# A mixture-of-experts down product with tokens held as 128 and 64 and a paired stationary operand

### What is the reference?

```python
T, E, M, H, C = 4096, 64, 352, 512, 192
buf = zeros((E * C, H)).at[slot].set(x[tok]).reshape(E, C, H)
g = einsum('ech,emh->ecm', buf, Wg)
u = einsum('ech,emh->ecm', buf, Wu)
out = einsum('ecm,ehm->ech', silu(g) * u, Wd).reshape(E * C, H)
y = sum(out[slot].reshape(T, K, H) * topk_w[..., None], axis=1)
```

### What does the change do?

The 192 tokens are held as tiles of 128 and 64. For the tile of 64, the low part and a second copy of the high part of the hidden activations stand side by side as 128 stationary columns, so that one matmul with the high down weights forms low x high in PSUM partitions 0 to 63 and high x high in 64 to 127, and one matmul of 64 columns adds high x low to the first 64: two matmuls for each hidden block in place of three. ScalarE makes the second copy (`hidden_again`) and copies one half of the bank to SBUF (`tail_out`), and VectorE adds the halves (`out_tail`). The gather, the transposes, the index table and the store follow the new tiles; the store is two DMAs.

```diff
-        h_hi, h_lo = sb("h_hi", [P, 2, MC, CAPACITY], F32R), sb("h_lo", [P, 2, MC, CAPACITY], F32R)
-        out_rows = sb("out_rows", [ROWS, 2, 2, D])
+        h = sb("h", [P, 2, MC, 2 * CAPACITY + ROWS[1]], F32R)
+        HI, LO, AGAIN = slice(0, CAPACITY), slice(CAPACITY, 2 * CAPACITY), slice(2 * CAPACITY, 2 * CAPACITY + ROWS[1])
+        out_rows = sb("out_rows", [P, 2, 2, D])
+        tail_low = sb("tail_low", [ROWS[1], D])
...
+            def store(x, place):
+                for t in range(2):
+                    sp.dma_start(out_of[x][AT[t], :], out_rows[0:ROWS[t], place, t, :]).then_inc(stored[place], 16)
...
-                    need(pe, out_s, 2 * e + (t - 3))
-                    r = slice(t * ROWS, (t + 1) * ROWS)
+                        pe.wait_ge(again_s, e)
+                    need(pe, (out_s, out_tail_s)[t], e - 1)
                     for m in range(MC):
-                        last = mm3(dn_ps[t][0:ROWS, :], h_hi[:, o, m, r], h_lo[:, o, m, r], dn_hi[:, o, m, :],
-                                   dn_lo[:, o, m, :], m == 0, m == MC - 1)
+                        hi = h[:, o, m, AT[t]]
+                        w_hi, w_lo = dn_hi[:, o, m, :], dn_lo[:, o, m, :]
+                        if t == 0:
+                            last = mm3(dn_ps[t][:], hi, h[:, o, m, CAPACITY:CAPACITY + P], w_hi, w_lo, m == 0, m == MC - 1)
+                        else:
+                            whole, part = dn_ps[t][:], dn_ps[t][0:ROWS[t], :]
+                            if m < MC - 1:
+                                pe.matmul(whole, h[:, o, m, CAPACITY + P:], w_hi, start=m == 0, stop=False)
+                                pe.matmul(part, hi, w_lo, start=False, stop=False)
+                            else:
+                                pe.matmul(part, hi, w_lo, start=False, stop=False)
+                                last = pe.matmul(whole, h[:, o, m, CAPACITY + P:], w_hi, start=False, stop=True)
                     last.then_inc(dn_done, 1)
...
+                def hidden_again():
+                    act.wait_ge(hid_s, MC * (e + 1))
+                    act.copy(h[:, par, :, AGAIN], hid[:, :, P:CAPACITY]).then_inc(again_s, 1)
...
-                def copy_out(x, t, place, turns):
-
-                    if t == 0:
-                        need(act, stored[place], 16 * turns)
-                    act.wait_ge(dn_done, 2 * x + (t + 1))
-                    act.copy(out_rows[:, place, t, :], dn_ps[t][0:ROWS, :]).then_inc(out_s, 1)
+                def copy_out(x, place, turns):
+
+                    need(act, stored[place], 32 * turns)
+                    act.wait_ge(dn_done, 2 * x + 1)
+                    act.copy(out_rows[:, place, 0, :], dn_ps[0][:]).then_inc(out_s, 1)
+
+                def tail_out(x):
+
+                    act.wait_ge(dn_done, 2 * x + 2)
+                    need(act, out_tail_s, x)
+                    act.copy(tail_low[:], dn_ps[1][ROWS[1]:P, :]).then_inc(tail_s, 1)
...
                 if at_least(e, 2):
-                    copy_out(e - 2, 1, par, half - 1)
+                    tail_out(e - 2)
...
                     hidden_hi(1)
                     hidden_hi(2)
+                    hidden_again()
...
+                def out_tail(x, place, turns):
+
+                    need(v, stored[place], 32 * turns)
+                    v.wait_ge(tail_s, x + 1)
+                    v.tensor_tensor(out_rows[0:ROWS[1], place, 1, :], dn_ps[1][0:ROWS[1], :], tail_low[:],
+                                    ALU.add).then_inc(out_tail_s, 1)
...
                 if ahead:
                     rows_lo(1)
+                if at_least(e, 2):
+                    out_tail(e - 2, par, half - 1)
                 if mid:
                     hidden_lo(0)
                     hidden(2)
```

More of the change, by code:

```diff
@@ L1181, in phase_b @@
     M = d["m"]
-    ROWS = CAPACITY // 2
+    ROWS = (P, CAPACITY - P)
+    AT = (slice(0, P), slice(P, CAPACITY))
+    assert 2 * ROWS[1] == P
     MC = -(-M // P)
@@ L1199, in phase_b @@
         ident = sb("b_ident", [P, P])
[L1200 to L1203, removed]
+        table_i, table_f = sb("table_i", [E, CAPACITY], I32), sb("table_f", [E, CAPACITY])
+        idxT = sb("idxT", [P, E, 2], I32)
+        idx_now = sb("idx_now", [P, 2, 2], I32)
+        rows = sb("rows", [P, 2, 2, D])
         gu_raw, dn_raw = sb("gu_raw", [P, 2, GU]), sb("dn_raw", [P, 2, DN])
@@ L1230, in phase_b @@
         h_hi_s, h_lo_s = sem("b_hidden_hi_done"), sem("b_hidden_lo_done")
+        idx_clear, again_s = sem("b_index_cleared"), sem("b_hidden_tail_copied")
         dn_done, out_s = sem("b_down_product_done"), sem("b_out_copied")
+        tail_s, out_tail_s = sem("b_tail_low_copied"), sem("b_out_tail_summed")
         def pipeline(eng, body):
@@ L1266, in _ @@
         def _(sp):
-            sp.dma_start(table_i[:], d["table"].rearrange("(k r) o -> k (r o)", r=ROWS)).then_inc(setup_in, 16)
+            sp.dma_start(table_i[:], d["table"].rearrange("(e s) o -> e (s o)", s=CAPACITY)).then_inc(setup_in, 16)
             sp.dma_start(ident[:], d["consts"][:, 0:P]).then_inc(setup_in, 16)
-            out_of = d["eo"].rearrange("(e t r) n -> e r t n", t=2, r=ROWS)
+            out_of = d["eo"].rearrange("(e s) n -> e s n", s=CAPACITY)
+            def store(x, place):
+                for t in range(2):
+                    sp.dma_start(out_of[x][AT[t], :], out_rows[0:ROWS[t], place, t, :]).then_inc(stored[place], 16)
             def body(e, par, half):
@@ L1285, in body @@
                 if at_least(e, 3):
-                    sp.wait_ge(out_s, 2 * (e - 2))
-                    sp.dma_start(out_of[e - 3], out_rows[:, 1 - par, :, :]).then_inc(stored[1 - par], 16)
+                    sp.wait_ge(out_s, e - 2)
+                    sp.wait_ge(out_tail_s, e - 2)
+                    store(e - 3, 1 - par)
             pipeline(sp, body)
@@ L1293, in _ @@
             for last in (E - 2, E - 1):
-                sp.wait_ge(out_s, 2 * (last + 1))
-                sp.dma_start(out_of[last], out_rows[:, last % 2, :, :]).then_inc(stored[last % 2], 16)
+                sp.wait_ge(out_s, last + 1)
+                sp.wait_ge(out_tail_s, last + 1)
+                store(last, last % 2)
             for n in range(2):
-                sp.wait_ge(stored[n], 16 * (E // 2))
+                sp.wait_ge(stored[n], 32 * (E // 2))
         @block.tensor
@@ L1308, in _ @@
             pe.wait_ge(idx_f_s, 1)
-            pe.transpose(bT_ps[0][0:ROWS, 0:P], table_f[:], ident[:]).then_inc(idx_turned, 1)
+            for t in range(2):
+                last = pe.transpose(bT_ps[t][0:ROWS[t], 0:E], table_f[:, AT[t]], ident[0:E, 0:E])
+            last.then_inc(idx_turned, 1)
             def body(e, par, half):
@@ L1322, in turn_rows @@
                             c = (2 * n + k) * P
-                            last = pe.transpose(bT_ps[n][:, k * CAPACITY + t * ROWS:k * CAPACITY + (t + 1) * ROWS],
-                                                rows[:, nxt, t, c:c + P], ident[0:ROWS, 0:ROWS])
+                            last = pe.transpose(bT_ps[n][:, k * CAPACITY + AT[t].start:k * CAPACITY + AT[t].stop],
+                                                rows[0:ROWS[t], nxt, t, c:c + P], ident[0:ROWS[t], 0:ROWS[t]])
                     last.then_inc(turned, 1)
@@ L1407, in hidden_hi @@
                     act.wait_ge(hid_s, MC * e + (m + 1))
-                    act.copy(h_hi[:, par, m, :], hid[:, m, :]).then_inc(h_hi_s, 1)
+                    act.copy(h[:, par, m, HI], hid[:, m, :]).then_inc(h_hi_s, 1)
+                def hidden_again():
+                    act.wait_ge(hid_s, MC * (e + 1))
+                    act.copy(h[:, par, :, AGAIN], hid[:, :, P:CAPACITY]).then_inc(again_s, 1)
                 def weights_hi(g):
@@ L1417, in down_hi @@
                     act.copy(dn_hi[:, par, :, :].rearrange("p m n -> p (m n)"), dn_raw[:, par, :]).then_inc(dn_hi_s, 1)
-                def copy_out(x, t, place, turns):
-                    if t == 0:
-                        need(act, stored[place], 16 * turns)
-                    act.wait_ge(dn_done, 2 * x + (t + 1))
-                    act.copy(out_rows[:, place, t, :], dn_ps[t][0:ROWS, :]).then_inc(out_s, 1)
+                def copy_out(x, place, turns):
[6 more added lines that the diff above has]
+                    act.copy(tail_low[:], dn_ps[1][ROWS[1]:P, :]).then_inc(tail_s, 1)
                 if at_least(e, 2):
-                    copy_out(e - 2, 0, par, half - 1)
+                    copy_out(e - 2, par, half - 1)
                 weights_hi(0)
@@ L1452, in body @@
                     hidden_hi(2)
+                    hidden_again()
                 if not at_most(e, E - 1):
-                    copy_out(e - 1, 0, 1 - par, half + par - 1)
-                    copy_out(e - 1, 1, 1 - par, half + par - 1)
+                    copy_out(e - 1, 1 - par, half + par - 1)
+                    tail_out(e - 1)
             pipeline(act, body)
@@ L1460, in _ @@
         def _(v):
```

(16 more changed lines are left out.)

### What did one profiled run look like?

One profiled execution on the slowest core, in us unless ns is written; L12 is line 12 of the kernel. 1 busy time (PEld: TensorE's weight loads), 2 busy tenths in 40 slices (PEclk: granted clock), 3 DMA queues, 4 the chain that ended last, 5 costly groups with the idle time before them and its releaser, 6 DMA issues. The chain is left out here.

```text
span 2129.6 us, 39237 instructions
## 1 busy us (share of the span) xinstructions
PE 1951.7 (92%) x13074; PEld 1664.2 (78%) x13074; DVE 1490.3 (70%) x2883; ACT 1253.4 (59%) x2431; POOL 987.2 (46%) x975
## 2 busy tenths in 40 slices
PE   3899999999998999619999999999999989999998
PEld 2677788777777777518989888888989868887877
DVE  3477777777777777426787877787777855665655
ACT  3567767777776777306777777777777731121111
POOL 2357777777776777541111111111111045555553
PEclk9899999999999999758999999999999989999999
DMA  4011111111111110017767676767767665655654
GB/s 151 31 50 51 49 49 49 49 49 49 49 59 40 49 59 32 29 61 256 267 246 271 244 271 247 268 251 259 257 253 266 232 221 185 196 187 182 192 182 153
DMA packets 105192, 321.63 MB, mean 151 GB/s; under 512 B 17729, under 2 KB 26177, under 8 KB 96577
## 3 DMA queue, kind: packets, MB, share of 16 engines
q1 hardware_dynamic: 75456, 245.49, 31.6%
q0 software_dynamic: 29696, 75.63, 12.0%
HBM read 270.58 MB, written 50.48 MB: 151 GB/s over the span
## 5 line engine op out<-in xcount | busy, mean ns | idle before, releaser
L1074 POOL TENSOR_TENSOR pT_lo<-probs,pT_hi 128x1024 fp32r<-128x1024 f32 x128 | 303.5, 2392 | 124.0 <-ACT pT_hi L580 123.6
L1538 POOL COPY idx_now<-idxT 96x2 int32 (+1 forms) x64 | 11.6, 181 | 545.3 <-PE bT_ps L1323 520.7
L1331 PE MATMUL gate_ps<-bT,gu_hi 128*128 128x384 f32 x768 | 239.7, 367 | 2.8 <-DVE bT L1497 2.8
L1331 PE MATMUL up_ps<-bT,gu_hi 128*128 128x384 f32 x768 | 240.5, 368 | 0.0
L1927 POOL DMA_INDIRECT c_rows<-expert_out_scratch,c_idx_now x192 | 203.2, 1058 | 66.2 <-issue 52.0
L1505 DVE TENSOR_TENSOR gu_lo<-gu_raw,gu_hi 128x1408 fp32r<-128x1408 f32 x128 | 207.5, 1621 | 30.3 <-ACT gu_hi L1413 30.3
L1126 POOL DMA_INDIRECT slot_token_scratch<-scat_tok,scat_idx x192 | 190.4, 991 | 67.8 <-issue 58.9
L1413 ACT CAST gu_hi<-gu_raw 128x1408 fp32r<-128x1408 f32 x128 | 176.4, 1378 | 44.2 <-DMA gu_raw<-in_experts_dram 44.2
L1333 PE MATMUL gate_ps<-bT,gu_lo 128*128 128x192 f32 x768 | 193.8, 252 | 0.0
L1333 PE MATMUL up_ps<-bT,gu_lo 128*128 128x192 f32 x768 | 193.7, 252 | 0.0
L1833 DVE SCALAR_TENSOR_TENSOR c_acc<-c_rows,c_w_now,c_acc 128x512 f32<-128x512 f32 x192 | 143.9, 750 | 64.7 <-DMA c_acc<-x_scratch 36.5
(11 more groups left out here) (239 smaller groups left out, 5775.8 us busy)
## 6 DMA issues: line engine op xcount, KB each, us to landing
gu_raw<-in_experts_dram SPq DMA_DIRECT2D x64, 1408.0 KB, 6.2
dn_raw<-in_experts_dram SPq DMA_DIRECT2D x64, 768.0 KB, 6.4
expert_out_scratch<-out_rows SPq DMA_DIRECT2D x64, 384.0 KB, 4.2
ctx_raw<-in_ctxT_dram SPq DMA_DIRECT2D x16, 512.0 KB, 4.4
x_raw<-in_x_dram SPq DMA_DIRECT2D x16, 512.0 KB, 3.4
x_rows<-in_x_dram SPq DMA_DIRECT2D x16, 512.0 KB, 4.3
x_scratch<-x_rows SPq DMA_DIRECT2D x16, 512.0 KB, 2.7
xn_scratch<-xn_rows SPq DMA_DIRECT2D x16, 512.0 KB, 2.9
```

The source lines that it names most:

```text
L1074: g.tensor_tensor(pT_lo[:, t, :, :], probs[:, t, :, :], pT_hi[:, t, :, :].bitcast(F32), ALU.subtract).then_inc(p_lo_s, 1)
L1331: pe.matmul(bank[:, 0:2 * CAPACITY], gu_hi[:, par, w:w + P], bT[:, par, kc, :, :].rearrange("p a t -> p (a t)"), start=kc == 0, stop=False)
```

### How long did it take before?

| | |
|---|---|
| median of 3 runs | 2129.47 us (2126.54 to 2135.35) |
| the profiled execution, its own time | 2131.41 us |
| span of its profile | 2129.6 us |
| mean granted TensorE clock | 0.964 |
| TensorE matmuls busy | 1951.7 us (92%) |
| VectorE busy | 1490.3 us (70%) |
| ScalarE busy | 1253.4 us (59%) |
| GpSimd busy | 987.2 us (46%) |

### Did it help?

Change in run time: +2.7%.

The changed kernel takes 2189.65 us (2187.04 to 2192.22, 4 runs) where the kernel before took 2132.41 us beside it: a ratio of 1.027, 95% interval 1.0245 to 1.0296. It is slower by 57 us; 2114 us had been forecast.

The account below looks back on a forecast made before the run. The prediction took TensorE to bound the expert stage: 0.69 us saved less 0.45 us of waiting is 0.24 us per expert, 15 us over 64 experts, giving 2114 us, range 2088 to 2131.

Parts of the forecast that it names:

- TensorE bounds the stage: Expert stage: TensorE busy all 200.00 us from 1200 to 1400 us, so removing a product shortens it unless TensorE must wait.
- Fifteen matmuls in place of eighteen: Down product of one expert: three fewer matmuls at 0.231 us each save 0.69 us, 44 us over 64 experts.
- The late add: Second tile's bank, freed by VectorE's add: 0.29 us wait plus 0.161 us exposed weight load, together 0.45 us per expert.
- The rest should hide: Low weight part's 0.42 us idle absorbs most of the add's shift; ScalarE's extra copy and the split store have room.
- The way to a slower kernel: Low weights delayed past the next up product's start: a further 0.4 us of waiting per expert, about 2139 us.

### Why was the prediction wrong?

The main cause of the measured slowdown is the row transposes. Put into the kernel before by itself, the new tiles made it 74 us slower (2209.18 us in a single execution, against 2135.18 us); with the two transposes of each height put next to each other, nothing else changed, the changed kernel fell from 2189.65 to 2156.41 us; with every transpose over 128 partitions, so that the height never changes, it fell by 70 us to 2120.02 us, of which the shorter turns account for 65 (0.51 us, 128 turns). The kernel before stood at 2132 us beside the changed kernel and at 2135 us beside these runs.

Point by point:

- TensorE bounds the stage, so that a matmul taken away counts in full: right. With the row transposes taken over all 128 partitions and VectorE's add moved to an earlier idle stretch, TensorE again has no wait, and the kernel takes 2090.97 us.
- Fifteen matmuls in place of eighteen save 0.69 us an expert: right. They still follow each other at 0.23 us, and the alternation of 128 and 64 stationary columns costs nothing.
- The late add makes TensorE wait 0.45 us an expert at the second tile: right. The trace shows 0.44, and moving the add saved 29 us, 0.45 us for each of 64 experts. The two parts came out a little apart, 0.33 us of waiting and 0.11 of exposed weight load where 0.29 and 0.16 had been added up, so that the close sum is partly luck.
- "The rest should hide": this step failed. It named the low weights, ScalarE's extra copy and the split store, all off TensorE, and left out that the transposes take the new tiles too. They are on TensorE, in a stage that TensorE bounds; their 384 columns in a turn are unchanged, and so they were silently taken as free. The sum lacked 1.18 us: minus 0.69, plus 0.44, plus 1.18 is 0.93 us an expert, 60 us over 64, where 57 were measured.
- The way to a slower kernel that the prediction named, the late add pushing the low weights past the next up product, did not happen: in the trace TensorE waits for VectorE only at the second tile's bank.

The Trainium skill, "TensorEngine Tiling (Array Packing)", section Key Properties, states that changing the array's tiling mode, not just the tile, drains TensorE. Its section Available Configurations lists those of 64 rows apart from those of 128. The trace is in line with this for the height: a passage took 0.15 to 0.26 us from start to start, where transposes of equal height, 128 or 64 rows, took 0.11. The section Available Configurations lists 128 rows by 64 columns as a configuration too; there the trace differs if such a matmul runs in that mode, since down matmuls of 128 and 64 columns alternated at 0.23 us with no loss.

What stays open: whether the lost time is the drain itself or only the weight load that can't run ahead was not separated. The rows show both together. Nor was the height told apart from the 64 moving columns that a transpose of 64 rows has here.

### What carries over to other kernels?

When a change alters the shape of a tile, list every instruction of the bounding engine that takes the tile, also those whose amount of work stays the same, and price the sequence of shapes, not each shape alone. Keep the operands of a run of matmuls at one height: group equal heights, or fill up a short one with cleared partitions (here a loss of 57 us became a gain of 15 with the full height alone, 5 of them in the loop). Where a bank is freed by an engine that runs late, place that copy in the engine's idle time; here that was worth a further 29 us.

### What did the runs show of the hardware?

- Operands of 96 rows between operands of 128 rows cost no passage (four transposes and the way back to full matmuls in 0.37 us, the starts 0.08 us apart); operands of 64 rows did (0.96 us).
- A height costs at the passage and not by itself: two transposes of 64 rows in sequence started 0.11 us apart, as two of 128 rows did; from one height to the other it took 0.15 to 0.26 us.
- Height and width differ: stationary operands of 64 columns between those of 128 columns cost nothing at 512 moving columns (0.23 us each).
